# Heads of Wo summed by VectorE inside the expert loop, attention over experts 12 to 61, ternary weights in eighths

## The chip, the cores and the metric

The kernel runs on one core of a Trainium2 chip. The metric is the device time of one execution in microseconds (us). A core has five engines that work side by side and wait for one another by semaphores: TensorE (PE in the profile; PEld are its weight loads), VectorE (DVE), ScalarE (ACT), GpSimd (POOL) and SyncE (SP, which here issues plain DMAs). Matrix products go to PSUM; operands lie in SBUF.

## The reference

Two layers over 2048 tokens of 256 columns. Layer 0, cut to what matters here:

```python
xn = layernorm(x)
k, v = xn @ Wk + bk, xn @ Wv + bv            # one key and value head, 128 wide
attn = softmax(v @ k.T / 128)                # per batch of 1024 tokens
s = concat_heads(attn @ v) @ Wo + bo         # 16 equal heads: Wo's heads may be summed first
g = silu(moe(xn) + shared_mlp(xn))           # 64 experts, 8 of them per token
x = x + s * g
```

`moe` routes each token to 8 of 64 experts (4 of 8 groups first), runs `silu(x @ w_gate) * (x @ w_up) @ w_down` with 88 hidden columns for each expert, and sums the weighted results; `shared_mlp` is one such network for all tokens. Layer 1 is a causal attention over sequences of two and a feed-forward whose weights are made ternary: `sign(round(w / mean(|w|)))`.

## The kernel before

The kernel writes out by hand what each engine does, in one function per engine; order on an engine is program order, and semaphores tie the engines together.

**Start.** Tokens stand in 16 tiles of 128. They are normalised (ScalarE, VectorE), turned by TensorE into `xT` (columns 0 to 4095 of the SBUF tensor `A`), and multiplied by the router. VectorE routes them in two halves of 8 tiles (`route(0)`, `route(1)`, lines 911 to 954, the same list of instructions twice), and `select` (960, 961) marks which token goes to which of the first 16 experts. TensorE makes positions of that (1424, 1425), VectorE and ScalarE make hot rows (`number`, 639 on ScalarE), TensorE adds them up to slots (1432) and indices, and only then GpSimd can gather the tokens of expert 0 by an indirect DMA (484). Meanwhile TensorE makes keys and values (1389, 1397, 1382). GpSimd, after its constants, sums the 16 heads of Wo (columns 4096 to 8191 of `A`) into `WoS` by 15 additions (474, 476). Two later uses wait for it: `project0`, and ScalarE before the shared network, because the buffers `sh_t`, `sh_a`, `sh_h` lie on top of Wo.

**Expert loop.** For each expert n of 64: GpSimd gathers its 128 tokens (484; seven are under way ahead), TensorE turns them (1530) and ScalarE copies that (704), TensorE multiplies by gate and up weights (1541), ScalarE takes the tanh (720), VectorE makes h in two passes (1125, 1127), TensorE turns h (1547) and ScalarE copies (711), TensorE multiplies by the down weights (1553), VectorE weighs the result (`put`, 1089) and GpSimd adds it to a sum in HBM by an indirect DMA (503). On each engine expert n's instructions stand with those of n - 1 and n - 2: VectorE's row for n is h(n), put(n - 2).

Beside these each engine does other things at fixed experts. `DOWN_AT`, `UP_AT` and `PRODUCT_AT` place the shared network (experts 1 to 8), `HOT_AT` the hot rows of expert groups 1 to 3 (`later_table`, whose part 0 waits for the slots of the group before), `DEN_AT` the sum of routing weights, `WEIGH_AT` four weighings, `TERN_AT` the ternary weights, `WAT` and the expert after it the weights of layer 1's attention (VectorE's 1113 to 1119). `beside(n)` spreads the 64 steps of layer 0's attention, 16 tiles of 4 steps, over experts 9 to 63. A tile's steps are:

- step 0: TensorE turns half of the softmax rows (1492) and projects the tile before with `WoS` (1500); ScalarE copies the turned half; VectorE takes the projected tile before (975, 977). At tiles 2 and 5 TensorE also makes slots of groups 2 and 3, at tiles 3 and 6 indices.
- step 1: TensorE makes the scores of the next tile (1481), VectorE their maximum (970).
- step 2: TensorE turns the other half (1492), VectorE copies it (993), ScalarE takes the exponentials of the next tile (681).
- step 3: TensorE multiplies by the values (1521), ScalarE copies the result.

The scores of tile 0, their maximum and exponentials stand one expert ahead of the first step (`START - 1`).

**After the loop** the last tile is projected, the sums are read back, and layer 1 runs in eight pairs of tiles.

Of the kernel before, what the change touches and what calls it, by code (L numbers as in the profile page):

```python
# [9 lines left out]
ACT = mybir.ActivationFunctionType  # L10
# [3 lines left out]
P = 128  # L14
# [32 lines left out]
START = 9  # L47
ACT_T = 10
LN_ACT = 12
SUM_AT, TERN_AT = 34, (38, 44, 50, 56)  # L50
# [17 lines left out]
W1_AT, W2_AT = (9, 10, 11, 12), (14, 16, 18, 20)  # L68
ORDER = [p + NP * i for p in range(NP) for i in range(2)]


def beside(n):

    done, now = (n - START) * BESIDE // (NE - START), (n + 1 - START) * BESIDE // (NE - START)
    return [(k // STEPS, k % STEPS) for k in range(max(done, 0), max(now, 0))]
# [14 lines left out]
def build(nc, q, router, Wkv, Wo, shared, sd, wgu_d, wdn_d, wqkv, wpo, wpo4, wfc, wpj, out):  # L90
# [9 lines left out]
    with ExitStack() as ctx:  # L100
# [62 lines left out]
        sh_t = [A[0:FF, 5632 + 512 * i:6144 + 512 * i] for i in range(2)]  # L163
        sh_a = A[0:FF, 6656:7168]
        sh_h = [A[0:FF, 7168 + 512 * i:7680 + 512 * i] for i in range(2)]
# [252 lines left out]
        def _(pool):  # L418
# [54 lines left out]
            pool.wait_ge(ld_wo, 16)  # L473
            then(pool.tensor_tensor(WoS[:, :], Wo_s[:, 0, :], Wo_s[:, 1, :], ALU.add))
            for h in range(2, HQ):
                ins = pool.tensor_tensor(WoS[:, :], WoS[:, :], Wo_s[:, h, :], ALU.add)
                if h < HQ - 1:
                    then(ins)
            ins.then_inc(wos_done, 1)
# [91 lines left out]
        def _(sc):  # L571
# [85 lines left out]
            def shared_gate(c):  # L657
                sc.wait_ge(sgu_ps, c + 1)
                if c >= 2:
                    sc.wait_ge(shT_ready, c - 1)  # L660
                sc.activation(sh_t[c % 2], bk_(4)[0:FF, :], ACT.Tanh, scale=0.5).then_inc(stanh_ready, 1)
# [7 lines left out]
            sc.wait_ge(wos_done, 1)  # L669
# [44 lines left out]
            for n in range(NE):  # L714
# [6 lines left out]
                if n:  # L721
                    take_h(n - 1)
                if n in DOWN_AT:
                    shared_out(*DOWN_AT[n])
# [17 lines left out]
                if n == SUM_AT:  # L742
                    sc.wait_ge(gw_ps, 1)
                    sc.activation(gwv[:, :], bk_(3)[:, 0:2], ACT.Copy, scale=1.0 / (FF1 * D)).then_inc(gw_ready, 1)
# [105 lines left out]
        def _(ve):  # L850
# [47 lines left out]
            def shared_product(c):  # L898
                ve.wait_ge(stanh_ready, c + 1)
                if c:  # L900
                    ve.wait_ge(shT_ready, c)
                then(ve.scalar_tensor_tensor(out=sh_a, in0=sh_t[c % 2], scalar=1.0, in1=bk_(4)[0:FF, :], op0=ALU.add, op1=ALU.mult))
                if c >= 2:
                    ve.wait_ge(sdn_ps, 2 * (c - 1))
                ve.tensor_tensor(sh_h[c % 2], sh_a, bk_(5)[0:FF, :], ALU.mult).then_inc(shT_ready, 1)
# [60 lines left out]
            select(0, 1)  # L966

# [131 lines left out]
            def ternarise(m, c):  # L1099

                w = (wfc_s, wpj_s)[m][:, FF1 * c:FF1 * c + FF1]
                to = (wfcT, wpjT)[m][:, :, :].rearrange("p k n -> p (k n)")[:, FF1 * c:FF1 * c + FF1]
                then(ve.tensor_scalar(tern_tmp[:, 0:FF1], w, nthr[:, m:m + 1], None, ALU.is_lt))
                ins = ve.scalar_tensor_tensor(out=to, in0=w, scalar=thr[:, m:m + 1], in1=tern_tmp[:, 0:FF1], op0=ALU.is_gt,
                                              op1=ALU.subtract)
                ins.then_inc(tern_ready, 1)
                ve.wait_ge(tern_ready, 2 * m + c + 1)
# [13 lines left out]
            for n in range(NE):  # L1121
# [16 lines left out]
                if n == DEN_AT:  # L1138
                    weights_sum()
                if n in WEIGH_AT:  # L1140
# [7 lines left out]
                if n in TERN_AT:  # L1148
                    ternarise(*divmod(TERN_AT.index(n), 2))
# [596 lines left out]
```

## Time and profile before

| | us |
|---|---|
| median of 3 runs | 425.54 |
| lowest and highest | 424.21, 427.04 |
| the profiled execution | 421.54 |
| its span, first to last instruction | 419.8 |

The profile is of one execution. Busy times are shares of its span. A timeline row gives the start in us, the length in us, the engine, the line of the kernel, the operation, what it writes and reads, and in brackets how long its engine had been idle and what ended that. "issue" is time in which the engine waited for nothing that the profile shows. `two` is PSUM, `F`, `W` and `A` are the large SBUF tensors, `acc_d` and `tok_d` lie in HBM. PEclk is the granted TensorE clock as a share of 2.4 GHz.

### The profile page before, as it was taken

To read this page: it belongs to the slowest core of one execution; us is meant where nothing else is said; L and a number is where in the kernel's file an instruction comes from. 1 tells how busy PE (TensorE), PEld (TensorE's weight loads), DVE (VectorE), ACT (ScalarE), POOL (GpSimd) and SP (SyncE) were. 2 spreads that over 40 slices of the span, in tenths; PEclk is the share of its full clock that TensorE was granted. 3 is DMA by queue.
4 is the path that set the end of the run, shared out by engine and by line. 5 is a ranking of instruction groups with operands and counts; after the bars stand their busy time and mean duration, and the time that the engine had idled before them with its cause. 6 is when DMAs were issued, how large, how long until landed. Compare 5 with 4: busy or idle time off the path is not lost.

```text
span 419.8 us, 7096 instructions
## 1 busy us (share of the span) xinstructions
PE 339.7 (81%) x2108; PEld 268.3 (64%) x2108; DVE 297.8 (71%) x950; ACT 208.8 (50%) x536; POOL 252.8 (60%) x237
## 2 busy tenths in 40 slices
PE   0997688997989898979799988594069888988893
PEld 0983345575776676868687876473048767877772
DVE  4699844647968864546467856854669988899875
ACT  3734235534643462474243444421147788766781
POOL 3693025656877756778878878754475655663311
PEclk9999699998999999999899999989559999999998
DMA  8955923448676879888878887544920000000001
GB/s 272 373 183 167 358 86 110 109 108 188 138 188 139 211 196 258 194 200 199 195 162 191 198 186 156 87 50 51 308 93 0 27 2 26 27 25 27 2 25 52
DMA packets 34041, 58.42 MB, mean 139 GB/s; under 512 B 3835, under 2 KB 20563, under 8 KB 33875
## 3 DMA queue, kind: packets, MB, share of 16 engines
q1 hardware_dynamic: 21715, 39.08, 28.8%
q0 software_dynamic: 12288, 18.88, 25.2%
q8 instruction: 18, 0.29, 0.3%
q14 instruction: 20, 0.16, 0.1%
HBM read 40.22 MB, written 17.73 MB: 138 GB/s over the span
## 4 chain that ended last, share of the span: by engine, by line
PE 48%; DVE 22%; issue 10%; ACT 10%; DMA 6%; POOL 3%; POOLq 0%; DVEq 0%; SPq 0%; ACTq 0%
PE two L1541 6%; PE two L1521 6%; PE two L1481 5%; PE two L1553 5%; PE two L1665 4%; PE two L1632 3%; PE two L1406 3%; PE two L1530 2%; PE two L1492 2%; DMA acc_d<-W,idxE 2%; DMA W<-tok_d,idxE 2%; PE two L1432 2%; ACT F L639 1%; PE two L1357 1%; PE two L1416 1%
## 5 line engine op out<-in xcount | busy, mean ns | idle before, releaser
L503 POOL DMA_INDIRECT acc_d<-W,idxE x64 | 102.8, 1606 | 43.1 <-DVE W L1089 18.6
L484 POOL DMA_INDIRECT W<-tok_d,idxE x56 | 57.6, 1028 | 40.5 <-DVE idxE L1051 23.8
L1125 DVE SCALAR_TENSOR_TENSOR W<-W,two 128x88 f32<-128x88 f32 x64 | 15.5, 242 | 54.6 <-ACT W L720 39.7
L704 ACT ACTIVATE W<-two 128x256 f32<-128x256 f32 x64 | 24.3, 380 | 37.1 <-PE two L1530 33.5
L1521 PE MATMUL two<-A,v 128*128 128x128 f32 x256 | 34.8, 294 | 8.1 <-issue 7.3
L1521 PEld LDWEIGHTS two<-A,v 128*128 128x128 f32 x256 | 33.5, 208 | 10.9 <-issue 10.5
L1665 PE MATMUL two<-W,A 128*128 128x257 f16 x256 | 29.9, 273 | 10.8 <-DVE F L1293 10.3
L1665 PEld LDWEIGHTS two<-W,A 128*128 128x128 f16 x256 | 24.0, 98 | 16.3 <-DVE F L1293 12.1
L1632 PE MATMUL two<-F,wfcT 128*128 128x256 f16 x256 | 32.3, 282 | 1.4 <-DVE F L1231 1.4
L788 ACT ACTIVATE two<-two,gwv 128x512 f32<-128x512 f32 x32 | 21.3, 665 | 23.5 <-PE two L1632 23.5
L1481 PE MATMUL two<-kT,vT 128*128 128x512 f32 x64 | 30.4, 596 | 2.7 <-DVE F L1042 1.4
L1541 PE MATMUL two<-W 128*128 128x176 f32 x160 | 31.3, 319 | 0.0
L1089 DVE TENSOR_SCALAR W<-two,W 128x256 f32<-128x256 f32 x56 | 26.7, 477 | 3.2 <-PE two L1553 3.0
L1632 PEld LDWEIGHTS two<-F,wfcT 128*128 128x128 f16 x256 | 25.0, 101 | 5.8 <-DVE F L1231 1.8
L970 DVE TENSOR_REDUCE nmax<-two 128x1 f32<-128x1024 f32 x16 | 19.6, 1223 | 12.1 <-PE two L1481 11.9
L1530 PE MATMUL two<-ident,W 128*128 128x128 f32 x112 | 22.0, 279 | 4.5 <-DMA W<-tok_d,idxE 2.5
L1553 PE MATMUL two<-W 88*128 88x256 f32 x80 | 24.3, 385 | 1.1 <-DVE W L1089 0.7
L1541 PEld LDWEIGHTS two<-W 128*128 128x128 f32 x160 | 24.5, 194 | 0.6 <-issue 0.4
L1530 PEld LDWEIGHTS two<-ident,W 128*128 128x128 f32 x112 | 14.6, 143 | 16.0 <-issue 11.5
L681 ACT ACTIVATE A<-two,nmax 128x1024 f32<-128x1024 f32 x16 | 17.8, 1115 | 12.1 <-DVE nmax L970 7.7
L1261 DVE TENSOR_TENSOR A<-two,A 128x512 f16<-128x512 f32 x32 | 21.9, 683 | 2.3 <-ACT W L801 1.8
L546 POOL TENSOR_TENSOR ny<-nv,expo 128x6 f32<-128x6 f32 (+2 forms) x10 | 11.5, 1149 | 17.8 <-DVE nv L1277 17.3
(239 smaller groups left out, 873.7 us busy)
## 6 DMA issues: line engine op xcount, KB each, us to landing
W<-in_gu SPq DMA_DIRECT2D x20, 352.0 KB
acc_d<-F SPq DMA_DIRECT2D x2, 2176.0 KB, 14.5
F<-in_gu SPq DMA_DIRECT2D x12, 352.0 KB
W<-in_dn SPq DMA_DIRECT2D x20, 176.0 KB
tok_d<-xr SPq DMA_DIRECT2D x2, 1280.0 KB, 5.8
F<-in_dn SPq DMA_DIRECT2D x12, 176.0 KB
x<-in_q SPq DMA_DIRECT2D x4, 512.0 KB, 6.6
A<-in_Wo SPq DMA_DIRECT2D x1, 2048.0 KB, 12.8
```

Of the source, the lines that this page charges most:

```text
L484: pool.indirect_dma_start(out=xg[n % XR], out_offset=None, in_=tok_d[:, :], in_offset=bass.IndirectOffsetOnAxis(ap=idxE[:, n:n + 1], axis=0))\
L503: pool.indirect_dma_start(out=acc_d[n % 2][:, :], out_offset=bass.IndirectOffsetOnAxis(ap=idxE[:, n:n + 1], axis=0), in_=ysb[n % YS], in_o ...
L704: sc.activation(xgT[n % 2], bk_(2)[:, 0:D].rearrange("p (k n) -> p k n", k=KH), ACT.Copy)\
L1089: ve.tensor_scalar(ysb[n % YS], bk_(3)[:, 0:D], xg[n % XR][:, D + n:D + n + 1], 0.5, ALU.mult, ALU.mult)\
L1261: ve.tensor_tensor(loT[p % 2][:, cols], fc_bank(n), hiT[p % 2][:, cols], ALU.subtract).then_inc(lo_ready, 1)
L1481: ins = pe.matmul(two[2][:, 512 * h:512 * h + 512], vT[:, rows], kT[:, at:at + 512], start=True, stop=True)
L1521: ins = pe.matmul(bk_(1)[:, 0:P], v[:, (ORDER[t] // NP) * NP + i, :], probT[t % 2][:, i, :], start=(i == 0), stop=(i == 7))
L1530: ins = pe.transpose(bk_(2)[:, P * k:P * k + P], xg[n % XR][:, P * k:P * k + P], ident[:, :])
L1541: ins = pe.matmul(gu[n % 2], xgT[n % 2][:, k, :], wgu[r][:, n % WG, k, :], start=(k == 0), stop=(k == KH - 1))
L1553: pe.matmul(bk_(3)[:, 0:D], hT[n % 2], wdn[(n // WG) % WR][:, n % WG, :], start=True, stop=True)\
L1632: ins = pe.matmul(to, wfcT[:, k, P * c:P * c + P], part[:, k, :], start=(i == 0), stop=(i == 3))
L1665: pe.matmul(z_bank(q_)[:, 0:D + 1], part[p % 2][:, at:at + P], wpj2[:, c, 0:D + 1], start=(c == 0 and part is hiT), stop=(c == FF1 // P - ...
```

## The change

VectorE sums the heads of Wo, a quarter of the columns at a time, in the rows of experts 7, 12, 14 and 15; GpSimd's additions and ScalarE's wait are gone. The shared network's buffers move from Wo's columns to the columns of `xT` whose tiles it has just read, one pair for each of four chunks. The attention steps are spread over experts 12 to 61, and the scores of tile 0 move to expert 11. The ternary weights are made in eight pieces of 512 columns, not four of 1024, at other experts. ScalarE takes the scale of the ternary weights ahead of its attention step.

```diff
-START = 9
+START, END = 12, 62
-SUM_AT, TERN_AT = 34, (38, 44, 50, 56)
+SUM_AT, TERN_AT = 34, (37, 39, 42, 44, 47, 49, 52, 54)
+HEADS_AT = (7, 12, 14, 15)
...
 def beside(n):
-    done, now = (n - START) * BESIDE // (NE - START), (n + 1 - START) * BESIDE // (NE - START)
-    return [(k // STEPS, k % STEPS) for k in range(max(done, 0), max(now, 0))]
+    done, now = [min(max(m - START, 0) * BESIDE // (END - START), BESIDE) for m in (n, n + 1)]
+    return [(k // STEPS, k % STEPS) for k in range(done, now)]
...
-        sh_t = [A[0:FF, 5632 + 512 * i:6144 + 512 * i] for i in range(2)]
-        sh_a = A[0:FF, 6656:7168]
-        sh_h = [A[0:FF, 7168 + 512 * i:7680 + 512 * i] for i in range(2)]
+        sh_t, sh_h = [[A[0:FF, 1024 * c + 512 * i:1024 * c + 512 * i + 512] for c in range(NT // SC)] for i in range(2)]
...
-            pool.wait_ge(ld_wo, 16)
-            then(pool.tensor_tensor(WoS[:, :], Wo_s[:, 0, :], Wo_s[:, 1, :], ALU.add))
-            for h in range(2, HQ):
-                ins = pool.tensor_tensor(WoS[:, :], WoS[:, :], Wo_s[:, h, :], ALU.add)
-                if h < HQ - 1:
-                    then(ins)
-            ins.then_inc(wos_done, 1)
...
-            sc.wait_ge(wos_done, 1)
             shared_gate(0)
...
                     take_h(n - 1)
+                if n == SUM_AT:
+                    sc.wait_ge(gw_ps, 1)
+                    sc.activation(gwv[:, :], bk_(3)[:, 0:2], ACT.Copy, scale=1.0 / (FF1 * D)).then_inc(gw_ready, 1)
...
+            def head_sum(i):
+
+                if i == 0:
+                    ve.wait_ge(ld_wo, 16)
+                cols = slice(D // 4 * i, D // 4 * i + D // 4)
+                ve.tensor_reduce(WoS[:, cols], Wo_s.rearrange("p h n -> p n h")[:, cols, :], AX.X, ALU.add).then_inc(wos_done, 1)
...
+                cols = slice(FF1 // 2 * c, FF1 // 2 * c + FF1 // 2)
+                w = (wfc_s, wpj_s)[m][:, cols]
+                to = (wfcT, wpjT)[m][:, :, :].rearrange("p k n -> p (k n)")[:, cols]
+                then(ve.tensor_scalar(tern_tmp[:, 0:FF1 // 2], w, nthr[:, m:m + 1], None, ALU.is_lt))
...
+                if n in HEADS_AT:
+                    head_sum(HEADS_AT.index(n))
                 if n in WEIGH_AT:
                     shared_weighed(4 * WEIGH_AT.index(n), 4 * WEIGH_AT.index(n) + 4)
...
                 if t == 0:
-                    pe.wait_ge(wos_done, 1)
+                    pe.wait_ge(wos_done, len(HEADS_AT))
```

GpSimd at the end of its constants, before, and then in the changed kernel. `WoS` is the sum of the heads, `W<-tok_d` the gather of an expert's tokens:

```order
L468 MEMSET nv 128x6
L469 MEMSET wpoS 64x256
L470 MEMSET wpoS 64x256
L471 MEMSET gsum 128x2
L474 TENSOR_TENSOR WoS<-A 128x256
L476 TENSOR_TENSOR WoS<-WoS,A 128x256 x14
L484 DMA W<-tok_d,idxE 128x320 x7
```

```order
L467 MEMSET nv 128x6
L468 MEMSET wpoS 64x256
L469 MEMSET wpoS 64x256
L470 MEMSET gsum 128x2
L476 DMA W<-tok_d,idxE 128x320 x7
```

The 15 additions are gone from the front of the gathers.

VectorE at experts 14 and 15, before (from expert 14's h on), and then in the changed kernel (from expert 14's put on). The first two rows of each expert make h, the third is put, `xr<-xr,den` a weighing of the shared network, `WoS<-A` a head sum, `A<-two` with 512 columns the copy of step 2, `rsum` and `rinv` step 3, `A<-two,rinv` the projected tile of step 0:

```order
L1125 SCALAR_TENSOR_TENSOR W<-W,two 128x88
L1127 TENSOR_TENSOR W<-W,two 128x88
L1089 TENSOR_SCALAR W<-two,W 128x256
L1081 TENSOR_SCALAR xr<-xr,den 128x256 x4
L970 TENSOR_REDUCE nmax<-two 128x1
L1125 SCALAR_TENSOR_TENSOR W<-W,two 128x88
L1127 TENSOR_TENSOR W<-W,two 128x88
L1089 TENSOR_SCALAR W<-two,W 128x256
L993 COPY A<-two 128x512
L997 TENSOR_SCALAR rsum<-rsum 128x1
L998 RECIPROCAL rinv<-rsum 128x1
```

```order
L1081 TENSOR_SCALAR W<-two,W 128x256
L958 TENSOR_REDUCE WoS<-A 128x64
L1073 TENSOR_SCALAR xr<-xr,den 128x256 x4
L985 COPY A<-two 128x512
L1117 SCALAR_TENSOR_TENSOR W<-W,two 128x88
L1119 TENSOR_TENSOR W<-W,two 128x88
L1081 TENSOR_SCALAR W<-two,W 128x256
L958 TENSOR_REDUCE WoS<-A 128x64
L989 TENSOR_SCALAR rsum<-rsum 128x1
L990 RECIPROCAL rinv<-rsum 128x1
L967 SCALAR_TENSOR_TENSOR A<-two,rinv,shared_s 128x256
L969 TENSOR_SCALAR A<-A,rden 128x256
```

Each of the two experts gets a head sum between its put and its attention step, and the attention there is at tile 0, not at tile 1.

TensorE at experts 61 and 62, from the turn of expert 62's tokens on, before, and then in the changed kernel. `W<-ident` with 128x128 is a turn of tokens, 128x176 the gate and up product, 88x128 the turn of h, `two<-W` 128x256 the down product, `two<-ident,A` step 2, `two<-A,v` step 3, `two<-WoS,F` a projection:

```order
L1530 MATMUL two<-ident,W 128x128 x2
L1541 MATMUL two<-F,W 128x176 x2
L1547 MATMUL two<-ident,W 88x128
L1553 MATMUL two<-F,W 128x256
L1492 MATMUL two<-ident,A 128x128 x4
L1500 MATMUL two<-WoS,F 128x256
L1530 MATMUL two<-ident,F 128x128 x2
L1541 MATMUL two<-W 128x176 x2
L1547 MATMUL two<-ident,W 88x128
L1553 MATMUL two<-W 128x256
```

```order
L1524 MATMUL two<-ident,W 128x128 x2
L1535 MATMUL two<-W 128x176 x2
L1541 MATMUL two<-ident,W 88x128
L1547 MATMUL two<-F,W 128x256
L1486 MATMUL two<-ident,A 128x128 x4
L1515 MATMUL two<-A,v 128x128 x8
L1524 MATMUL two<-ident,F 128x128 x2
L1535 MATMUL two<-W 128x176 x2
L1541 MATMUL two<-ident,W 88x128
L1547 MATMUL two<-W 128x256
```

In the changed kernel the last tile's steps 2 and 3 stand at expert 61; before, its step 0 stood there, and its steps 2 and 3 followed at expert 63.

## Rows read from the trace of the kernel before

**Rows 1.** The page's busy times, shares of the span and instructions.

```profile
PE 339.7 (81%) x2108; PEld 268.3 (64%) x2108; DVE 297.8 (71%) x950; ACT 208.8 (50%) x536; POOL 252.8 (60%) x237
```

**Rows 2.** Windows: a heading, then busy us and instructions of each engine in two stretches.

```profile
core 0: us, PE busy (x) PEld busy (x) DVE busy (x) ACT busy (x) POOL busy (x), PEclk, DMA share, GB/s
...
103.40:126.00 22.60, 20.32 (x121) 16.86 (x120) 18.30 (x71) 12.35 (x40) 17.41 (x14) 0.94 0.75 172
...
201.90:259.40 57.50, 50.97 (x313) 42.80 (x313) 37.87 (x93) 23.90 (x76) 46.92 (x35) 0.97 0.82 186
```

**Rows 3.** Timeline of GpSimd: the head sums and the first gather.

```profile
23.85 12.20 POOL L476 TENSOR_TENSOR WoS<-WoS,A 128x256 f32<-128x256 f32 x14
59.83 1.55 POOL L484 DMA_INDIRECT W<-tok_d,idxE  x1 [23.77 <-DVE idxE L1051]
```

**Rows 4.** Timeline of VectorE: five marks in the routing of both halves.

```profile
20.82 0.69 DVE L915 TENSOR_TENSOR F<-xr,router_s 128x512 f32<-128x512 f32 x1 [0.79 <-ACT xr L599]
...
23.08 0.84 DVE L925 TENSOR_TENSOR F<-F 128x128 f32<-128x128 f32 x1
...
33.91 0.69 DVE L915 TENSOR_TENSOR F<-xr,router_s 128x512 f32<-128x512 f32 x1
...
37.10 0.29 DVE L925 TENSOR_TENSOR F<-F 128x128 f32<-128x128 f32 x1
...
44.86 0.37 DVE L960 TENSOR_SCALAR F<-F 128x256 f16<-128x256 f32 x1
```

**Rows 5.** Timeline of TensorE between the selection and the first slots.

```profile
46.01 0.39 PE L1424 MATMUL two<-F 128*128 128x256 f16 x1 [6.76 <-DVE F L961]
...
46.41 3.62 PE L1397 MATMUL two<-A,F 128*128 128x512 f32 x4
...
52.81 1.88 PE L1397 MATMUL two<-A,F 128*128 128x512 f32 x4
...
55.63 1.92 PE L1432 MATMUL two<-F 128*128 128x256 f16 x16 [0.51 <-ACT vT L627]
```

**Rows 6.** Windows, columns as in rows 2: the stretch around that pause's end.

```profile
44.00:51.00 7.00, 4.99 (x11) 2.74 (x12) 6.16 (x40) 0.77 (x2) 0.00 (x0) 0.55 1.05 390
```

**Rows 7.** Timeline of ScalarE and of TensorE at the first softmax.

```profile
101.78 1.11 ACT L681 ACTIVATE A<-two,nmax 128x1024 f32<-128x1024 f32 x1 [3.65 <-DVE nmax L970]
...
103.04 1.11 PE L1492 MATMUL two<-ident,A 128*128 128x128 f32 x4 [2.46 <-ACT A L681]
```

**Rows 8.** VectorE's groups in the loop: busy us, mean ns | idle before.

```profile
L970 DVE TENSOR_REDUCE nmax<-two 128x1 f32<-128x1024 f32 x16 | 19.6, 1223 | 12.1 <-PE two L1481 11.9
...
L993 DVE COPY A<-two 128x512 f32<-128x512 f32 x16 | 10.9, 679 | 0.0
...
L1117 DVE TENSOR_REDUCE wpoS<-F 64x256 f32<-64x1024 f32 x1 | 1.9, 1886 | 0.0
```

**Rows 9.** TensorE's groups of the attention steps in the loop, same columns.

```profile
L1521 PE MATMUL two<-A,v 128*128 128x128 f32 x256 | 34.8, 294 | 8.1 <-issue 7.3 <-DVE A L993 0.9
L1481 PE MATMUL two<-kT,vT 128*128 128x512 f32 x60 | 28.5, 597 | 2.7 <-DVE F L1042 1.4 <-DVE idxE L1051 1.1
...
L1492 PE MATMUL two<-ident,A 128*128 128x128 f32 x128 | 19.8, 277 | 2.5 <-ACT A L681 2.5
```

**Rows 10.** Timeline of TensorE: three pauses late in the loop.

```profile
205.02 3.65 PE L1521 MATMUL two<-A,v 128*128 128x128 f32 x16 [3.10 <-issue]
...
257.99 0.44 PE L1530 MATMUL two<-ident,W 128*128 128x128 f32 x2 [1.40 <-DMA W<-tok_d,idxE]
...
272.57 0.31 PE L1547 MATMUL two<-ident,W 128*88 128x128 f32 x1 [4.46 <-DVE W L1127]
...
273.74 3.41 PE L1521 MATMUL two<-A,v 128*128 128x128 f32 x16
```

**Rows 11.** Timeline of GpSimd: two adds, one gather apart.

```profile
267.58 1.59 POOL L503 DMA_INDIRECT acc_d<-W,idxE  x1 [0.30 <-issue]
...
270.77 1.59 POOL L503 DMA_INDIRECT acc_d<-W,idxE  x1 [0.30 <-issue]
```

More of the change, by code:

```diff
@@ L658, in shared_gate @@
                 sc.wait_ge(sgu_ps, c + 1)
-                if c >= 2:
-                    sc.wait_ge(shT_ready, c - 1)
-                sc.activation(sh_t[c % 2], bk_(4)[0:FF, :], ACT.Tanh, scale=0.5).then_inc(stanh_ready, 1)
+                sc.activation(sh_t[c], bk_(4)[0:FF, :], ACT.Tanh, scale=0.5).then_inc(stanh_ready, 1)
             def shared_out(c, j):
@@ L741, in _ @@
                         sc.wait_ge(gsum_ready, m + 1)
-                if n == SUM_AT:
-                    sc.wait_ge(gw_ps, 1)
-                    sc.activation(gwv[:, :], bk_(3)[:, 0:2], ACT.Copy, scale=1.0 / (FF1 * D)).then_inc(gw_ready, 1)
                 if n == WAT:
@@ L899, in shared_product @@
                 ve.wait_ge(stanh_ready, c + 1)
[L900 to L905, printed above, removed]
+                then(ve.scalar_tensor_tensor(out=sh_h[c], in0=sh_t[c], scalar=1.0, in1=bk_(4)[0:FF, :], op0=ALU.add, op1=ALU.mult))
+                ve.tensor_tensor(sh_h[c], sh_h[c], bk_(5)[0:FF, :], ALU.mult).then_inc(shT_ready, 1)
             def flat(a):
@@ L1099, in ternarise @@
             def ternarise(m, c):
[L1101 to L1107, printed above, removed]
+                cols = slice(FF1 // 2 * c, FF1 // 2 * c + FF1 // 2)
+                w = (wfc_s, wpj_s)[m][:, cols]
+                to = (wfcT, wpjT)[m][:, :, :].rearrange("p k n -> p (k n)")[:, cols]
+                then(ve.tensor_scalar(tern_tmp[:, 0:FF1 // 2], w, nthr[:, m:m + 1], None, ALU.is_lt))
+                ve.scalar_tensor_tensor(out=to, in0=w, scalar=thr[:, m:m + 1], in1=tern_tmp[:, 0:FF1 // 2], op0=ALU.is_gt,
+                                        op1=ALU.subtract).then_inc(tern_ready, 1)
+                ve.wait_ge(tern_ready, 4 * m + c + 1)
             def low_weights():
@@ L1148, in _ @@
                 if n in TERN_AT:
-                    ternarise(*divmod(TERN_AT.index(n), 2))
+                    ternarise(*divmod(TERN_AT.index(n), 4))
                 if n == WAT + 1:
@@ L1415, in shared_down @@
                     at = P * (2 * j + i)
-                    ins = pe.matmul(bk_(0)[:, D * i:D * i + D], sh_h[c % 2][:, at:at + P], sdn, start=True,
+                    ins = pe.matmul(bk_(0)[:, D * i:D * i + D], sh_h[c][:, at:at + P], sdn, start=True,
                                     stop=True)
@@ L1673, in square_sums @@
                 ins.then_inc(z_ps, 1)
-            pe.wait_ge(tern_ready, 4)
+            pe.wait_ge(tern_ready, 8)
             column_sums()
```

## The prediction

> **What bounds the kernel now.** I read the busy shares first [rows 1]. No engine reaches the span: TensorE 81%, VectorE 71%, GpSimd 60%. Such averages hide stages, so the table of windows came next [rows 2]. From 201.9 to 259.4 us, inside the expert loop, TensorE is busy for 50.97 of 57.50 us and GpSimd for 46.92. From 103.4 to 126 us, experts 9 to 15, VectorE is at 18.30 of 22.60 as well. The loop therefore has two tight engines almost everywhere and a third, VectorE, in one place. Only there do added VectorE instructions cost anything near their own length.
>
> The start is different. Up to the first gather at 59.83 us [rows 3] the chain of waits runs through VectorE: routing of both halves of the tokens, selection, positions, indices. Nothing in the expert loop can begin before. The timelines of GpSimd and VectorE are to be laid side by side here. GpSimd sums the 16 heads of Wo until 23.85 + 12.20 = 36.05 us, and then idles 23.77 us until the indices come [rows 3]. VectorE runs the same list of instructions twice, once for each half of the tokens. L925 takes 0.84 us the first time, inside the head sums, and 0.29 us the second time, after them [rows 4].
>
> The third thing to look at is what follows a pause of TensorE: after 6.76 us without work four matmuls of L1397 take 3.62 us, a little later four of the same line take 1.88 [rows 5], and in that stretch the granted clock averages 0.55, mostly the 1.2 GHz level [rows 6].
>
> **The change part by part.** All terms are made against the profiled execution: span 419.8 us, 421.54 us with what lies around it. The median of the runs shown, 425.54 us, is 4.0 us above; I add the sum to the median.
>
> *Start, head sums off GpSimd: -4.0 us.* From its first instruction to L925 the first half takes 23.08 - 20.82 = 2.26 us and the second, still inside the head sums, 37.10 - 33.91 = 3.19; the undisturbed one is shorter by 0.93. From L925 to the end it is 33.91 - 23.08 = 10.83 us inside, and 44.86 - 37.10 = 7.76 outside [rows 4], a difference of 3.07. Together 4.0. VectorE has no idle time in this list, and the next link, TensorE's positions, waits for its end [rows 5], so the path is shorter by the whole amount. GpSimd's 15 additions themselves are worth nothing: it idles behind them. Bounds: 0, if the stretching has another cause, and -4.0.
>
> *Start, shorter pause of TensorE: -1.0.* Its pause becomes 6.76 - 4.0 = 2.8 us. If the clock then stays up, the four matmuls give back 3.62 - 1.88 = 1.7 us, and ScalarE's numbering waits for them. But 2.46 us of pause before 103.04 also ended in four transposes of 1.11 us [rows 7], so it may still fall. Bounds 0 and -1.7; I take a little over half. The Trainium skill (TensorE: Matmul & The Clock Gate, Part 1) says that the throttled state is the default and activity lifts it; the pause of 2.46 us agrees with it. By that rule 2.8 us of pause would still bring the lower clock, this term would be 0 and the forecast 420.0.
>
> *Head sums on VectorE, attention later, experts 7 to 24: +2.7.* No row shows the new reduction (128x64 out of 1024). The rows beside it read 1024 elements: L970 with one result takes 1.22 us, L1117 with 256 results, read with the same stride between heads, 1.89 us [rows 8]. These are the bounds; 64 results lie nearer to the first, so 1.4 each. The Trainium skill (VectorE: DVE Perf Modes, The perf-mode tier table) knows only one speed for tensor_reduce whatever the pattern; L970's 1.22 agrees with it and L1117's 1.89 does not. By it each sum would cost 1.22 and the term would be 0.7 less.
> Attention begins three experts later. At expert 8 VectorE's reduction for the first softmax stood behind the routing weights, ScalarE waited 3.65 us for it and TensorE 2.46 [rows 7]. That is gone: -2.5. The head sum at expert 7 hides but for 0.4. In experts 9 to 15 VectorE gets three head sums (+4.2), loses one copy of 0.68 and two passes over one column (-1.0), and TensorE's first projection now waits for the last head sum in the same expert, with VectorE in turn behind that projection (+1.0): net +4.2. Of these, VectorE's 22.60 - 18.30 = 4.3 us of idle time [rows 2] take up about 3.0. In experts 16 to 23 it has one reduction (1.22) and one copy (0.68) more and one projected tile fewer (two passes over 256 columns, taken as 0.9): +1.0. At expert 19 a new wait arises. The masks of group 3 wait for the slots of group 2, which TensorE used to issue at expert 16 and now issues in that same expert, behind four transposes (4 x 0.28 [rows 9]) and with 1.92 us of its own [rows 5]; VectorE's whole queue (projection, slots, softmax maximum) stands behind it: +2.6 after what VectorE does meanwhile. Sum -2.5 + 0.4 + 4.2 - 3.0 + 1.0 + 2.6 = +2.7. Bounds: -7 if GpSimd alone paces this stretch, +6.8 with 1.89 a sum and that wait doubled.
>
> *Denser steps and ternary eighths, experts 24 to 58: -0.4.* Between these marks four more attention steps must be done than before. A tile costs TensorE (34.8 + 28.5 + 19.8)/16 = 5.2 us [rows 9], a step 1.3: +5.2. Against it, the ternary step of expert 38 disappears as an obstacle. It kept VectorE from the copy that the next product needs: TensorE paused 3.10 us and then took 3.65 instead of 34.8/16 = 2.18 us [rows 10]. Halves now stand behind that copy at other experts: -4.2, as a third of a microsecond is usual there. And TensorE waited 1.40 us at 257.99 for a gather [rows 10] that a later TensorE meets landed: -1.4. Eight smaller pairs cost VectorE about 1 us more in all, hidden behind TensorE here. Bounds -5.6 and +5.2.
>
> *Tail, no attention in experts 62 and 63: -3.8.* After put 57 there are two steps fewer, -2.6. VectorE's L1117 and L1118 still hold h of expert 59, but TensorE now has a product and a turn to do meanwhile, so that its pause of 4.46 us shrinks and the following product need not take 3.41 us instead of 2.18 [rows 10]: -1.2. GpSimd is no obstacle: without gathers it adds every 1.59 + 0.30 = 1.9 us [rows 11]. Bounds -2 and -5.5.
>
> *Costless:* the shared MLP in the freed inputs (waits that were met anyway), the gate scale taken earlier on ScalarE.
>
> Sum: -4.0 - 1.0 + 2.7 - 0.4 - 3.8 = -6.5 us. From 421.54 that is 415.0; on the median's scale 425.5 - 6.5 = 419.0 us. Layer 1 after the loop stays as it is.
>
> **The rivals.** *GpSimd paces the loop.* Its gather and add take 270.77 - 267.58 = 3.19 us per expert [rows 11] with nothing but issue time between, for most of experts 30 to 56. If that, and not TensorE or VectorE, decides from expert 7 on, the 168.6 us from the add of expert 7 to that of 57 shrink to 50 x 3.19 = 159.5: -9 in the place of +2.7 and -0.4, and less left for the tail (say 0). With -5 at the start: 425.5 - 14 = 411.5 us. Against it: the one pause of TensorE that is put down to a gather is those 1.40 us [rows 10], so it ran nearly unheld.
>
> *The start's gain is given back by VectorE.* Head sums at 1.89 and the wait at expert 19 in full make the third term +6.8; start -4.0, the next term -0.4, tail -2: +0.4, so 425.9 us. For it speaks how full VectorE is in experts 9 to 15.
>
> *Slower: TensorE is made to pause again and again.* Fourteen experts carry two steps where nine did, and a copy that VectorE delivers late costs a pause plus the slow product behind it, 3.10 + 1.47 = 4.6 us as at 205.02 [rows 10]. Two such pauses eat the gain (428); from the third on (433) the change is slower by over 1%. Against it: of the doubled pairs only those with both last steps of a tile wait for the copy, and there are four instead of three.
>
> *The stretching has another cause* than the head sums, and the first term is missing: 423.0 us.
>
> **How the numbers follow.** Forecast case 0.47, GpSimd's pace 0.20, gain given back 0.22, repeated pauses 0.06, no effect at the start 0.05. 1% of the median, 4.3 us, is about what a measurement here can tell from no change: faster means under 421.3. The forecast case lies under it nearly always (0.44), GpSimd's pace always, the given-back case about one time in five, the last case rarely: 0.70 faster. Slower is 0.06, the same 0.24. The range runs from GpSimd's pace, 411.5, to the given-back case, 426.0.
>
> **What would show it.** Right: L925 of the first half at 0.29 us and the second half's end some 4 us earlier; first gather at 54.5 to 56 us; the new reductions at 1.2 to 1.9 us; VectorE almost without idle time in experts 12 to 23, with one idle time before the masks at expert 19; no pause of TensorE over 2 us around expert 39; GpSimd's last add some 6.5 us earlier than now. Wrong: routing as long as now; pauses of TensorE of 3 us or more at experts with two steps; GpSimd with issue gaps alone from expert 7 to 57.

## The result and the profile after

The changed kernel takes 427.2 us (median of 34 runs, 423.5 to 429.6), the kernel before 424.6 in the same runs; the ratio is 1.0054, 95% interval 1.0036 to 1.0073. So it is 2.3 us slower by the ratio: within the 1% that was called no change, and 8 us above the forecast.

The two profiled executions differ by more than the medians: the span is 427.9 us against 419.8. Each kernel's single runs spread over some 6 us, and here a low one stands beside a high one. The traces say where time goes; how much an edit is worth is taken from the ratios.

GpSimd's own list is the best ruler for this loop, since its last add ends it: that moment is the first gather, plus its busy time, plus its idle time. Its groups from 54 to 300 us, before and then after (busy us, mean ns | idle us ahead, by what ended it):

```profile
L503 POOL DMA_INDIRECT acc_d<-W,idxE x64 | 102.8, 1606 | 43.1 <-DVE W L1089 18.6 <-issue 14.5 <-DMA acc_d<-W,idxE 10.0
L484 POOL DMA_INDIRECT W<-tok_d,idxE x56 | 57.6, 1028 | 40.5 <-DVE idxE L1051 23.8 <-issue 14.9 <-DMA acc_d<-W,idxE 0.9
```

```profile
L495 POOL DMA_INDIRECT acc_d<-W,idxE x64 | 102.5, 1601 | 56.4 <-DVE W L1081 37.3 <-issue 15.0 <-DMA acc_d<-W,idxE 4.1
L476 POOL DMA_INDIRECT W<-tok_d,idxE x56 | 57.5, 1027 | 47.3 <-DVE idxE L1043 30.5 <-issue 14.6 <-DVE W L1081 1.5
```

The busy times agree within 0.4 us. The first gather comes 5.28 us earlier (54.55 against [rows 3]), but the adds wait 56.4 - 43.1 = 13.3 us more: 18.7 us more for `put`, VectorE's weighing of an expert's result (L1081), and 5.9 us less for an earlier add to land. Idle time between gathers grows by 0.1 once the wait for the first indices is taken out (47.3 - 30.5 against 40.5 - 23.8). -5.3 + 13.3 - 0.3 makes 7.7, and the last add starts 7.6 us later. The question is only which puts are late.

**Start.** It became shorter as forecast. VectorE's routing, both halves:

```profile
21.74 0.69 DVE L900 TENSOR_TENSOR F<-xr,router_s 128x512 f32<-128x512 f32 x1 [0.78 <-ACT xr L591]
...
24.00 0.29 DVE L910 TENSOR_TENSOR F<-F 128x128 f32<-128x128 f32 x1
...
31.75 0.69 DVE L900 TENSOR_TENSOR F<-xr,router_s 128x512 f32<-128x512 f32 x1
...
34.01 0.29 DVE L910 TENSOR_TENSOR F<-F 128x128 f32<-128x128 f32 x1
...
41.77 0.38 DVE L945 TENSOR_SCALAR F<-F 128x256 f16<-128x256 f32 x1
```

From the first of these rows to the last it is 20.03 us, in [rows 4] 24.04: the 4.0 us of the first term, with L910 at 0.29 in both halves. The list begins 0.9 us later than before in this execution, so its end is 3.1 us earlier. TensorE's part answers to [rows 5]:

```profile
42.93 0.28 PE L1418 MATMUL two<-F 128*128 128x256 f16 x1 [1.62 <-DVE F L946]
...
43.16 1.88 PE L1391 MATMUL two<-A,F 128*128 128x512 f32 x4
...
60.63 0.41 PE L1524 MATMUL two<-ident,W 128*128 128x128 f32 x2 [2.25 <-DMA W<-tok_d,idxE]
...
62.12 1.38 PE L1535 MATMUL two<-W 128*128 128x176 f32 x4
```

The pause before the positions is 1.62 us in the place of 6.76, and the product behind it runs at 1.88. But there is a new pause of 2.25 us, in which TensorE waits for the first gathered tokens, and behind it products run at half speed (1.38 us; 0.76 is usual). In the windows, with the granted clock as the third number from the end:

```profile
42.00:51.00 9.00, 7.06 (x28) 3.79 (x29) 5.94 (x35) 5.74 (x16) 0.00 (x0) 1.00 1.04 358
...
61.00:65.00 4.00, 3.38 (x14) 3.20 (x14) 1.12 (x6) 1.40 (x4) 3.09 (x4) 0.57 0.44 131
```

In this execution the slow stretch has moved, not gone: from 44 to 51 us [rows 6] to 61 to 65. At the first add (73.21 us against 75.44) 2.2 of the 5.3 us are left. The Trainium skill (TensorE: Matmul & The Clock Gate, Part 1) has the throttled state as the default, which activity lifts; the second term's other figure, nothing gained, followed that. The trace has both: 1.00 behind 1.62 us of pause at 43 us, 0.57 behind 2.25 us at 61.

Not every execution loses this much at the start. Four of the runs below (early_slots, hot_later, sums_tree, end64) have the same code up to expert 6. In their traces the first add starts at 71.72, 69.30, 69.44 and 70.19 us, 3.7 to 6.1 us earlier than before, and in the last three the granted clock is 1.00 from 42 to 95 us. So part of the 7.6 us between the two last adds is this execution's own: at the first add it stands 1.5 to 3.9 us behind those four.

**Experts 7 to 17.** A head sum is at the upper bound, as the two other strided reductions are, not near the contiguous one (busy us, mean ns | idle before):

```profile
L962 DVE TENSOR_REDUCE nmax<-two 128x1 f32<-128x1024 f32 x16 | 19.6, 1223 | 17.8 <-PE two L1475 17.7
...
L958 DVE TENSOR_REDUCE WoS<-A 128x64 f32<-128x1024 f32 x4 | 7.6, 1893 | 0.0
...
L1109 DVE TENSOR_REDUCE wpoS<-F 64x256 f32<-64x1024 f32 x1 | 1.9, 1937 | 0.0
```

A contiguous reduction of 1024 elements out of SBUF, with 16 results, stands beside them in the same trace and takes no longer than L962 out of PSUM:

```profile
97.01 1.22 DVE L1063 TENSOR_REDUCE den<-F 128x16 f32<-128x1024 f32 x1
```

The Trainium skill (VectorE: DVE Perf Modes, The perf-mode tier table) gives tensor_reduce one speed; 1.89 us against 1.22 for the same 1024 elements differs from that, and the measurement decides. TensorE then pauses three times: 2.12 us at 99.6 for an h that stands behind the sum at expert 7, 2.01 at 108.2, and 2.66 at 122.1 for a copy that VectorE delivers late.

```profile
108.21 0.66 PE L1486 MATMUL two<-ident,A 128*128 128x128 f32 x4 [2.01 <-ACT A L670]
...
122.12 2.98 PE L1515 MATMUL two<-A,v 128*128 128x128 f32 x16 [2.66 <-DVE A L985]
```

With the sums off VectorE (sums_gpsimd_late below) these are 1.37, 1.85 and 1.03 us. The second is thus not made by the sums: it is the pause of [rows 7], 2.46 us there, which the later start of attention was to remove. ScalarE still waits 3.31 us for VectorE's maximum. put(7) comes 4.4 us earlier than before the change, put(17) 0.1: 4.2 us are lost in between.

**Experts 19 and 22.** Here is the bulk of the loss. VectorE and TensorE in expert 19, then TensorE in expert 22:

```profile
138.78 0.23 DVE L998 TENSOR_SCALAR F<-F 128x256 int16<-128x256 int16 x1 [1.98 <-PE two L1426]
...
139.17 1.37 DVE L1003 TENSOR_SCALAR F<-F 128x256 f16<-128x256 int16 x8
140.47 0.47 DVE L967 SCALAR_TENSOR_TENSOR A<-two,rinv,shared_s 128x256 f32<-128x256 f32 x1
...
142.15 0.29 DVE L1034 TENSOR_TENSOR F<-F 128x128 f16<-128x128 f32 x1
```

```profile
136.76 1.91 PE L1426 MATMUL two<-F 128*128 128x256 f16 x16
142.59 2.90 PE L1475 MATMUL two<-kT,vT 128*128 128x512 f32 x4 [3.92 <-DVE F L1034]
...
154.15 0.17 PE L1433 MATMUL two<-F 128*128 128x16 f16 x1
156.53 3.19 PE L1475 MATMUL two<-kT,vT 128*128 128x512 f32 x4 [2.21 <-DVE idxE L1043]
```

Slots (L1426), indices (L1433) and the scores of the next tile (L1475) use the same PSUM buffer, so a score waits until VectorE has spread the slots or taken the indices. With attention in experts 12 to 61, steps 0 and 1 of tiles 2 and 3 fall into the same experts, 19 and 22: at 19 the score stands directly behind VectorE's whole chain of masks, comparisons, projection and spread slots, at 22 behind the projection and the taken indices. TensorE waits 3.92 and 2.21 us, and each score then runs mostly at the lower clock (granted 0.65 and 0.59 on average), 2.90 and 3.19 us where 1.88 is usual. GpSimd feels both as waits for a put:

```profile
148.56 1.59 POOL L495 DMA_INDIRECT acc_d<-W,idxE  x1 [6.99 <-DVE W L1081]
...
162.50 1.59 POOL L495 DMA_INDIRECT acc_d<-W,idxE  x1 [4.09 <-DVE W L1081]
```

put(17) starts 0.1 us earlier than before the change, put(18) 7.6 later, put(21) 10.5 later.

**From expert 36 on** GpSimd sets the pace: over 21 experts its adds stand 3.20 us apart, with one wait of 0.8 us for a put. The pause of 3.10 us [rows 10] is gone, but the adds of experts 36 to 57 took 3.24 us each before. From put(57) on, the tail brings the last put 3.3 us and the last add 1.4.

### The profile page after: what moved, and what is told of

Its sections match the earlier page's. It is cut to its first block, busy times and chain, and to the rows that moved or that the text cites. A ratio compares the mean times of both kernels' runs of the same rounds, so it can differ in the third digit from the quotient of the medians.

```text
span 427.9 us, 7086 instructions
## 1 busy us (share of the span) xinstructions
PE 346.5 (81%) x2108; PEld 269.4 (63%) x2108; DVE 302.6 (71%) x962; ACT 208.3 (49%) x536; POOL 240.5 (56%) x222
## 4 chain that ended last, share of the span: by engine, by line
PE 52%; DVE 21%; ACT 9%; issue 9%; DMA 6%; POOL 2%; SPq 0%; DVEq 0%; POOLq 0%; ACTq 0%
PE two L1475 7%; PE two L1515 7%; PE two L1535 7%; PE two L1547 5%; PE two L1659 3%; PE two L1351 3%; PE two L1524 3%; PE two L1486 3%; PE two L1400 2%; PE two L1626 2%; DMA acc_d<-W,idxE 2%; ACT F L631 2%; PE two L1426 2%; PE two L1361 2%; DMA x<-in_q 2%
## 5 line engine op out<-in xcount | busy, mean ns | idle before, releaser
L495 POOL DMA_INDIRECT acc_d<-W,idxE x64 | 102.5, 1601 | 56.4 <-DVE W L1081 37.3
L476 POOL DMA_INDIRECT W<-tok_d,idxE x56 | 57.5, 1027 | 47.3 <-DVE idxE L1043 30.5
L1515 PE MATMUL two<-A,v 128*128 128x128 f32 x256 | 33.1, 284 | 9.6 <-issue 7.0
L1515 PEld LDWEIGHTS two<-A,v 128*128 128x128 f32 x256 | 30.9, 196 | 13.8 <-issue 13.6
L1475 PE MATMUL two<-kT,vT 128*128 128x512 f32 x64 | 34.3, 662 | 6.2 <-DVE F L1034 3.9
L1659 PE MATMUL two<-W,A 128*128 128x257 f16 x256 | 30.0, 273 | 10.9 <-DVE F L1287 10.1
L1659 PEld LDWEIGHTS two<-W,A 128*128 128x128 f16 x256 | 24.0, 98 | 16.6 <-DVE F L1287 11.9
L1535 PE MATMUL two<-W 128*128 128x176 f32 x160 | 33.4, 335 | 0.0
L962 DVE TENSOR_REDUCE nmax<-two 128x1 f32<-128x1024 f32 x16 | 19.6, 1223 | 17.8 <-PE two L1475 17.7
L1081 DVE TENSOR_SCALAR W<-two,W 128x256 f32<-128x256 f32 x56 | 26.7, 477 | 1.3 <-PE two L1547 1.3
L1535 PEld LDWEIGHTS two<-W 128*128 128x128 f32 x160 | 26.5, 207 | 0.5 <-issue 0.4
L1475 PEld LDWEIGHTS two<-kT,vT 128*128 128x128 f32 x64 | 12.7, 204 | 16.7 <-issue 16.0
```

The lines of the kernel that those rows point to most:

```text
L476: pool.indirect_dma_start(out=xg[n % XR], out_offset=None, in_=tok_d[:, :], in_offset=bass.IndirectOffsetOnAxis(ap=idxE[:, n:n + 1], axis=0))\
L495: pool.indirect_dma_start(out=acc_d[n % 2][:, :], out_offset=bass.IndirectOffsetOnAxis(ap=idxE[:, n:n + 1], axis=0), in_=ysb[n % YS], in_o ...
L1081: ve.tensor_scalar(ysb[n % YS], bk_(3)[:, 0:D], xg[n % XR][:, D + n:D + n + 1], 0.5, ALU.mult, ALU.mult)\
L1475: ins = pe.matmul(two[2][:, 512 * h:512 * h + 512], vT[:, rows], kT[:, at:at + 512], start=True, stop=True)
L1515: ins = pe.matmul(bk_(1)[:, 0:P], v[:, (ORDER[t] // NP) * NP + i, :], probT[t % 2][:, i, :], start=(i == 0), stop=(i == 7))
L1535: ins = pe.matmul(gu[n % 2], xgT[n % 2][:, k, :], wgu[r][:, n % WG, k, :], start=(k == 0), stop=(k == KH - 1))
```

## The experiments

Theory S: the score behind slots and indices at experts 19 and 22. Theory V: the head sums on VectorE. Theory D: two attention steps in 14 experts where 9 had two are too dense. All ratios are to the kernel before, run on the same chip; 0.1% is 0.42 us.

**early_slots**: the changed kernel, slots and indices behind step 3 of the tile before (VectorE's `spread_slots` and `take_indices` likewise).

```diff
                 if step == 0:
...
-                    if t in SLOTS_TILE:
-                        slots(SLOTS_TILE[t])
-                    if t in TURN_TILE:
-                        indices(TURN_TILE[t])
...
                     ins.then_inc(o_ps, 1)
+                    if t + 1 in SLOTS_TILE:
+                        pe.wait_ge(probs_ready, t + 2)
+                        slots(SLOTS_TILE[t + 1])
+                    if t + 1 in TURN_TILE:
+                        pe.wait_ge(probs_ready, t + 2)
+                        indices(TURN_TILE[t + 1])
```

> The changed kernel, but the slots of groups 2 and 3 and their indices are issued one attention step earlier (behind step 3 of the tile before), so that TensorE's next score no longer stands directly behind VectorE's work on them in experts 19 and 22. Theory S (the start's gain is lost there: in the trace put(17) comes 0.1 us earlier than before the change, put(21) 10.5 us later): these waits and the lower clock behind them are gone; 417 to 421 us, 6 to 10 less than the changed kernel's 427.2, and put(21) at about 152 to 156 us. Theory V (the head sums on VectorE, four of 1.9 us, eat it): no change, 426 to 428. Theory D (fourteen experts with two attention steps instead of nine are too dense for TensorE): no change either, 426 to 428.

Measured: 418.5 us, 0.9852 (0.981 to 0.989), 2.0% or 8.6 us less than the changed kernel (6.6 to 10.5, with both intervals combined). TensorE's score group after the change, and then here:

```profile
L1475 PE MATMUL two<-kT,vT 128*128 128x512 f32 x64 | 34.3, 662 | 6.2 <-DVE F L1034 3.9 <-DVE idxE L1043 2.2
```

```profile
L1475 PE MATMUL two<-kT,vT 128*128 128x512 f32 x64 | 31.8, 621 | 0.0
```

Both waits are gone and the scores are 2.5 us shorter in sum. put(21) starts at 151.4, in the changed kernel at 161.8. Before the edit the two waits, 6.1 us, were all but 0.1 us of what the 64 matmuls waited. Experts 44 and 47 carry the same pair of steps without slots or indices, and there no score waited. S holds.

**attention_only** and **attention_early**: the same test on the kernel before, with neither the early start nor sums on VectorE. The first has `START, END = 12, 62` and the changed `beside`, and ScalarE takes the gate scale early, as the change does; the second adds the edit above.

> The kernel before, with one part of the change: attention in experts 12 to 61 (and the gate scale taken earlier on ScalarE, which that needs). Heads are summed by GpSimd at the start, ternary weights are made in quarters. Theory S: slower than before by 4 to 9 us (428 to 433), with TensorE's waits of 2 to 4 us ahead of the scores at experts 19 and 22. Theory D: slower by 3 to 6 us, spread over experts 24 to 58. Theory V: not slower, 421 to 425, as VectorE has three experts more without attention and no sums.

Measured: 432.0 us, 1.0174 (1.013 to 1.022).

> attention_only with slots and indices one attention step earlier: the second test of theory S, without any early start and without head sums on VectorE. If the loss of attention in experts 12 to 61 is the order at experts 19 and 22, the ratio falls by the same 2.0% as from the changed kernel to early_slots, from 1.017 to 0.995 to 1.000, and put(21) stands within 2 us of before's against put(17). If the density of the steps takes part (theory D), it stays at 1.005 or above.

Measured: 422.7 us, 0.9936 (0.990 to 0.997), 2.4% or 10.1 us less (7.7 to 12.5). TensorE's scores at experts 19 and 22, first without and then with the edit:

```profile
141.40 3.75 PE L1481 MATMUL two<-kT,vT 128*128 128x512 f32 x4 [3.91 <-DVE F L1042]
...
156.51 2.53 PE L1481 MATMUL two<-kT,vT 128*128 128x512 f32 x4 [2.21 <-issue]
```

```profile
135.55 1.88 PE L1481 MATMUL two<-kT,vT 128*128 128x512 f32 x4
...
148.12 1.88 PE L1481 MATMUL two<-kT,vT 128*128 128x512 f32 x4
```

The order costs 8.6 us in one kernel and 10.1 in the other. So D does not explain the loss: with the same density, the kernel with this attention is faster than the kernel before as soon as the scores are free. What density costs by itself was not measured.

**hot_later**: the changed kernel with the masks of group 3, and the work that follows them, one expert or two later.

```diff
-          19: (3, 0), 20: (3, 1), 21: (3, 2), 23: (3, 3)}
+          20: (3, 0), 21: (3, 1), 23: (3, 2), 24: (3, 3)}
-NUMBER_AT = {1: (1, 0), 2: (1, 1), 10: (2, 0), 11: (2, 1), 20: (3, 0), 21: (3, 1)}
+NUMBER_AT = {1: (1, 0), 2: (1, 1), 10: (2, 0), 11: (2, 1), 21: (3, 0), 23: (3, 1)}
```

> The changed kernel, slots and indices where the change has them, but the masks of group 3 (masks and eight comparisons of 0.25 us each) made beside expert 20 in the place of 19, the low parts at 21 and 23, the numbering at 21, 23 and 24. Theory S1 (at expert 19 it is this work, ahead of the spread slots in VectorE's queue, that holds the score, as the prediction's third term has it for VectorE alone): put(18) comes 4 to 6 us earlier against put(17) than in the changed kernel; the wait at expert 22 stays; 421.5 to 424.5 us. Theory S2 (TensorE's score stands behind slots and spread slots, whatever is ahead of them): at most 2 us less, 425 to 427.

Measured: 424.6 us, 0.9996 (0.995 to 1.004). The median lies between the two forecasts, but the trace is clear:

```profile
136.72 1.95 PE L1475 MATMUL two<-kT,vT 128*128 128x512 f32 x4 [1.39 <-DVE F L1034]
149.67 3.26 PE L1475 MATMUL two<-kT,vT 128*128 128x512 f32 x4 [2.21 <-DVE idxE L1043]
```

At expert 19 the wait falls from 3.92 to 1.39 us and the clock stays up; from put(17) to put(18) it loses 3.6 us against before, where the change loses 7.8. The 4.2 us between them are within the 4 to 6 of S1. Expert 22 is as it was. So the masks ahead in VectorE's queue make about half of the loss at expert 19 (S1).

**sums_gpsimd_late** and **start_alone**: GpSimd sums the heads behind its first eight gathers, in the changed kernel, and in the kernel before with the shared buffers in the turned inputs.

```diff
...
+            for i in range(8):
+                add_head(i)
             pool.wait_ge(acc_init, 2 * 16)
             for n in range(NE):
+                if n + 8 < HQ - 1:
+                    add_head(n + 8)
...
```

In start_alone, and in sums_only below, ScalarE too takes the gate scale early, as the change does.

> The changed kernel, but the heads of Wo are summed by GpSimd again: eight additions behind its first eight gathers, where it idles 8.15 us, and one each ahead of the gathers of experts 7 to 13; VectorE sums nothing. Theory V: 4 x 1.9 us of VectorE and the pauses of TensorE behind them (2.12, 2.01, 2.66 us at 99.6, 108.2 and 122.1) are gone; 419 to 422 us. Theory S: the part up to expert 17 becomes 1 to 3 us shorter, but the waits at experts 19 and 22 stay: 424.5 to 427. Theory D: 424.5 to 427. If additions of GpSimd stretch VectorE's instructions here as they did in the routing, experts 0 to 6 give 1 to 2 us back.

Measured: 423.2 us, 0.9985 (0.995 to 1.002), 2.9 us less than the changed kernel (1.4 to 4.5): V takes part, but is the smaller loss. The waits at 19 and 22 stay (3.97 and 2.21 us).

> The kernel before with the first two terms of the prediction alone: heads summed by GpSimd behind its first eight gathers and in experts 0 to 6, so that neither the routing nor VectorE in the loop carries them; attention in experts 9 to 63, ternary weights in quarters, as before. By the prediction -4.0 and -1.0: 418.5 to 420 us (0.986 to 0.989). If the first gather's data comes late, as put(0) at only 2.2 to 3.7 us earlier in four traces with the early start shows, -2 to -3.5: 0.992 to 0.995. If GpSimd's 13 us of additions hold its adds up in experts 0 to 7: 0.996 to 1.002.

Measured: 421.4 us, 0.9926 (0.988 to 0.997), or -3.1 us (-5.1 to -1.2). The puts are 4.6 us earlier up to expert 6 and 2.7 at expert 13. Between put(13) and put(14) 1.6 us more are lost:

```profile
120.10 2.82 PE L1519 MATMUL two<-A,v 128*128 128x128 f32 x16 [2.06 <-issue]
...
123.14 1.38 PE L1539 MATMUL two<-F,W 128*128 128x176 f32 x4
```

A pause of 2.06 us, and behind it the lower clock, stand where the kernel before pauses 1.42 us and goes on at full speed.

**sums_only**: the kernel before with sums by VectorE beside experts 5, 7, 11 and 12, the shared buffers in the turned inputs, attention and ternary weights as before.

> The kernel before, with the other part of the change: heads summed by VectorE beside experts 5, 7, 11 and 12, shared buffers in the turned inputs; attention stays in experts 9 to 63, ternary weights in quarters. Theory S and theory D: the start's gain stays in part, as nothing is made denser: 420.5 to 423.5 us against 424.6. Theory V: the sums take back what the start gives, 424 to 428. In each case the first gather is issued at 54 to 55.5 us, about 5 earlier than before the change.

Measured: 424.1 us, 1.0001 (0.997 to 1.003). Against start_alone the sums take 3.2 us (0.9 to 5.5), about all that the start gives. In this kernel V is right.

**sums_tree**: early_slots, the heads added in whole rows.

```diff
-                cols = slice(D // 4 * i, D // 4 * i + D // 4)
-                ve.tensor_reduce(WoS[:, cols], Wo_s.rearrange("p h n -> p n h")[:, cols, :], AX.X, ALU.add).then_inc(wos_done, 1)
+                to, more = ((0, 4), (8, 12), (0, 8), (0, 2))[i]
+                n_ = 2 if i == 3 else 4
+                ins = ve.tensor_tensor(Wo_s[:, to:to + n_, :], Wo_s[:, to:to + n_, :], Wo_s[:, more:more + n_, :], ALU.add)
...
```

> early_slots, with the heads summed by VectorE in the same four places but in whole rows: three additions of 1024 elements, one of 512 and one of 256 in the place of four reductions that read with a stride. From rows of 128x512 additions at 0.68 us I estimate 1.2 to 1.4 us each in the place of 1.89, and 2.3 to 3 us less in all. If the sums' length on VectorE is what costs, the ratio to before is 0.978 to 0.982 against early_slots' 0.985; if the mere presence of a piece of work beside experts 7, 12, 14 and 15 costs (the order, not the length), it stays within 0.2% of early_slots.

Measured: 417.6 us, 0.9872 (0.983 to 0.991). VectorE is relieved as estimated:

```profile
L959 DVE TENSOR_TENSOR A<-A 128x1024 f32<-128x1024 f32 x3 | 3.6, 1213 | 0.0
...
L959 DVE TENSOR_TENSOR A<-A 128x512 f32<-128x512 f32 x1 | 0.7, 678 | 0.0
```

With 0.43 for the last addition that is 4.7 us in the place of 7.6. Yet the time is that of early_slots within the intervals, and the ratio lies above the 0.978 to 0.982 that shorter sums were to give. So a gain from shorter sums is not shown; what it is in the sums that costs stays open.

**eighths_only**: the kernel before, ternary weights in eighths at experts 37, 40, 43, 46, 47, 49, 53, 54.

> The kernel before, with the ternary weights alone made in eighths, at experts behind whose h no copy of a second half of the probabilities stands (37, 40, 43, 46, 47, 49, 53, 54). By the fourth term of the prediction the pause of TensorE of 3.10 us and the slow product behind it go: -3.0 to -4.5 us, 0.989 to 0.993. The three ratios on record (attention alone 1.017, sums alone 1.000, all 1.005) leave -1.2% for this part if the parts add. If GpSimd paces experts 37 to 57 anyway, nothing comes of it: 0.998 to 1.002.

Measured: 423.5 us, 0.9998 (0.996 to 1.004). TensorE's pause falls from 3.10 us [rows 10] to 0.99:

```profile
206.58 2.02 PE L1522 MATMUL two<-A,v 128*128 128x128 f32 x16 [0.99 <-issue]
```

Nothing comes of it: from 210 to 272 us GpSimd idles ahead of its adds for issue time almost alone, 6.5 of 6.8 us, and in the kernel before already for 5.2 of 6.2.

```profile
L503 POOL DMA_INDIRECT acc_d<-W,idxE x20 | 32.1, 1605 | 6.8 <-issue 6.5 <-DVE W L1089 0.3
```

**end64**: early_slots with attention up to expert 63 (ternary steps at 37, 40, 43, 44, 47, 50, 53, 54).

> early_slots, with attention in experts 12 to 63 in the place of 12 to 61 (twelve experts with two steps instead of fourteen; ternary steps moved to experts that suit this order). By the fifth term of the prediction the free tail was worth 3.8 us and the denser steps cost about as much as two steps, 2.6: slower than early_slots by 1 to 3 us (0.988 to 0.992). If GpSimd's adds pace the tail anyway, as its last add 3.1 us behind the last put in the changed kernel's trace (1.3 before) lets one think, the tail was worth 1.5 and the sum is -1 to +1: 0.982 to 0.988.

Measured: 422.7 us, 0.9985 (0.996 to 1.002), 1.3% or 5.6 us slower than early_slots (3.5 to 7.8, with both intervals combined). From put(57) to put(63) it takes 16.7 us, in early_slots 11.9. By the ratio the free tail is worth what the fifth term gave it, or more, as end64 has also two experts fewer with two steps. The two traces show less: the last add starts at 288.8 us in end64 and at 287.2 in early_slots, where it follows the last put by 3.1 us in the place of 1.3.

**both** (early_slots with GpSimd's late sums) and **loads_later** (both, with two groups of expert weights held back):

```diff
             for g in range(2, WR):
+                if g == 3:
+                    sp.wait_ge(gu_ps, 1)
                 load_experts(g)
```

> Both edits of the first four runs in one: slots and indices one attention step earlier, and heads summed by GpSimd behind its first gathers. If the two losses are apart (experts 7 to 17 the sums, 18 to 22 the slots), their gains add: 8.7 + 3.0 us less than the changed kernel, a ratio to before of 0.977 to 0.981, 414 to 416 us. If GpSimd or TensorE paces the loop from then on, the second gain is swallowed: 0.984 to 0.987.

Measured: 413.9 us, 0.9789 (0.975 to 0.983). The two losses add: 11.3 us less than the changed kernel, 8.6 + 2.9 apart. This is 2.1% faster than the kernel before (1.7 to 2.6%), and more against the changed one.

> The kernel `both`, with the weights of experts 6 to 9 (1.06 MB) loaded after the first expert's product in the place of ahead of the first gathers. If the first gather's data is late because the DMA engines are busy with these loads (share 0.97 from 40 to 56 us), it lands 2 to 3.5 us earlier, TensorE's wait for it (1.1 to 2.3 us) goes, and the time falls by 2 to 3 us against both: 0.971 to 0.975. If it is late for another reason, no change: 0.977 to 0.981. If experts 6 to 9 then wait for their weights, slower.

Measured: 414.3 us, 0.9762 (0.972 to 0.981), not to be told from both. The first gather, and the turns of experts 0 and 1, in loads_later:

```profile
55.62 1.55 POOL L478 DMA_INDIRECT W<-tok_d,idxE  x1 [32.01 <-DVE idxE L1051]
```

```profile
59.30 0.38 PE L1532 MATMUL two<-ident,W 128*128 128x128 f32 x2
60.79 0.41 PE L1532 MATMUL two<-ident,W 128*128 128x128 f32 x2 [1.11 <-DMA W<-tok_d,idxE]
```

Expert 0's tokens are turned 3.68 us after their gather is issued, without a wait, with the DMA engines at a share of 0.09 from 56 to 58 us; in the kernel `both` it is 3.74 us, at 0.52. Neither waits for the first gather, so this pair does not test what the loads do to it. The changed kernel's trace waits: 6.08 us from issue to turn, at a share of 0.81. Whether the loads make it late there stays open.

## Why the prediction was wrong

*The first term, -4.0, held*: 4.0 us of routing, measured on VectorE.

*The second, -1.0, came up to the first gather and varies between executions behind it.* The pause shrank further than forecast. In the changed kernel's trace the slow stretch then came back behind the first gather, and with 2.25 us of waiting it left 2.2 of the 5.3 us at the first add; in the four traces with the same start 3.7 to 6.1 us are left there, around the 5.0 of both terms. Start_alone, with both terms and GpSimd's additions moved behind its gathers, gives 3.1 us in all (1.2 to 5.1).

*The third, +2.7, is the step that failed.* In the trace the adds lose 8.7 us from experts 0 to 24, over the bound of 6.8. Three things were off. The head sum was taken near the contiguous reduction (1.4 us) and measured 1.89, the strided one; off VectorE, the sums give 2.9 us back. The -2.5 for TensorE's pause at the first softmax did not come in full: that pause is still 2.01 us. And "At expert 19 a new wait arises", +2.6, the largest miss, followed the wait along VectorE's queue alone. The score that TensorE holds for that same VectorE work was not seen, nor that expert 22 repeats it with the indices, nor the lower clock behind both. The order costs 8.6 to 10.1 us in the two kernels where it was undone. early_slots, attention_early and hot_later, which remove all or part of it, agree. The prediction's own sign of being wrong, "pauses of TensorE of 3 us or more at experts with two steps", stands in the trace: 3.92 us at expert 19.

*The fourth, -0.4*: the pause was the ternary step's, as said, and it went. Its 4.2 us did not come, because GpSimd paces that stretch; alone on the kernel before, the edit gives -0.1. Here the first rival's mechanism was right for experts 36 to 57, though not, as it had it, from 7 on. With the later attention the eighths seem to matter: attention_only, with quarters, stands level with the changed kernel from put(18) to put(35) and ends its adds 4.2 us later. That is one pair of traces; it was not tried apart.

*The fifth, -3.8*: in the traces the tail brings the last put 3.3 us, near the term, but the last add only 1.4. "GpSimd is no obstacle" was not so: the last add follows the last put by 3.1 us, before the change by 1.3. By the ratio end64 gives the tail 5.6 us; why the two differ stays open.

The rival nearest in mechanism and in time is "TensorE is made to pause again and again", whose case of two pauses stood at 428 us. At experts 19 and 22 the wait and the slow score behind it cost 3.92 + 1.02 and 2.21 + 1.31 = 8.5 us, close to its two of 4.6. But it expected them at the copy of step 2, not at the scores. The rival "the start's gain is given back by VectorE" (425.9 us) had the sums at 1.89 right, but its doubled wait was still too small. Parts alone give +7.4 (attention), 0.0 (start and sums) and -0.1 us (eighths), the whole +2.3: they do not add. Why not has a reading only for the eighths, which GpSimd hides in the kernel before.

## What to carry to other kernels

When a schedule is stretched or moved, list which steps now fall into one slot, and for each pair ask which buffer they share: a wait that was met one slot earlier becomes a stall of two engines. Follow a new wait to the engine that comes next on the same buffer, not only to the one that waits first. And before a pause is priced, look whether the engine that ends the loop (here GpSimd's adds) waited for it at all.

## What was not expected of the hardware

A reduction of 1024 elements read at a stride of 256 elements takes 1.89 us on VectorE, contiguous 1.22, out of PSUM as out of SBUF; an addition of two rows of 1024 takes 1.21. The granted clock is not a function of the pause alone. In the kernel before TensorE pauses 1.97 us at 185.4 and the clock stays at 1.00 from 180 to 200; in eighths_only it pauses 1.98 us at 186.0 and the clock is 0.87 from 180 to 190 and 0.79 from 190 to 200. With the same code at the start, pauses and clock came out differently: the clock is 0.57 from 61 to 65 us in the changed kernel, 0.81 from 42 to 51 in early_slots, and 1.00 from 42 to 95 in hot_later, sums_tree and end64. So a slow stretch seen behind a pause in one trace cannot be priced as certain, nor can its removal.
